# Down products of 22 more expert steps as three fp32r matmuls, with every engine's queue reordered

## The diff under test

The constant that says from which step on the down product is split goes from 36 to 14. With it the weighed tiles of steps 14 to 35 get a cast (`act_high`) and a subtraction (`act_low`), and their `down` takes the branch with three fp32r matmuls. The low parts of the down weights (`dn_low`, with `dn_high` on ScalarE) are made earlier, spread up to the weighing of step 23. The queues of all engines are put in another order from the start to step 41; no instruction but those of the split is added or removed. The functions themselves stay as they are.

```diff
@@ -49,7 +49,7 @@
 EPS_IN, EPS_ATTN = 1e-5, 1e-14
 SRING = 3
 LAG = 4
-SPLIT_FROM = 36
+SPLIT_FROM = 14
 WARM = 19
 RING = 4
 GU = 2 * P
...
@@ -349,11 +349,11 @@
             for r in range(2):
                 sp.dma_start(mask_add[r * half_p:(r + 1) * half_p].rearrange("p t s -> p (t s)"),
                              mask_pairs[r].partition_broadcast(half_p)).then_inc(ld_mask, 16)
+            rows(2, CH, ld_x)
             swapped(0, 1, ld_swap0)
             rows(1, 2, ld_x1)
+            context(2, CH, ld_c)
             columns(1, 2, ld_xt[1])
-            context(2, CH, ld_c)
-            rows(2, CH, ld_x)
             columns(2, CH, ld_xt[2])
             swapped(1, CH, ld_swap)
             sp.dma_start(vec_row[:], vec.partition_broadcast(P)).then_inc(ld_vec, 16)
...
-            add_beta(2)
+            inverse_root(3, 1)
             normalise_probs(15)
-            add_beta(3)
-            inverse_root(3, 1)
+            inverse_root(1, 2)
+            add_b2(2)
             split_lo(3)
-            inverse_root(1, 2)
+            dn_low(0)
             split_lo(4)
             split_lo(5)
-            split_lo(6)
-            add_b2(2)
             inverse_root(1, 3)
-            dn_low(0)
             inverse_root(2, 2)
-            dn_low(1)
             weigh(4)
+            add_beta(3)
             weigh(5)
             weigh(6)
             weigh(7)
+            inverse_root(3, 2)
             weigh(8)
             weigh(9)
             weigh(10)
+            add_b2(3)
+            split_lo(6)
             weigh(11)
-            add_b2(3)
-            inverse_root(3, 2)
             weigh(12)
+            inverse_root(2, 3)
             weigh(13)
             weigh(14)
+            split_lo(7)
             weigh(15)
             weigh(16)
+            dn_low(1)
             weigh(17)
-            inverse_root(2, 3)
+            dn_low(2)
             weigh(18)
             weigh(19)
             weigh(20)
-            dn_low(2)
+            inverse_root(3, 3)
             dn_low(3)
             weigh(21)
             weigh(22)
-            inverse_root(3, 3)
             weigh(23)
-            split_lo(7)
+            dn_low(4)
             weigh(24)
+            split_lo(8)
             weigh(25)
             weigh(26)
             weigh(27)
-            split_lo(8)
             weigh(28)
             weigh(29)
             weigh(30)
-            dn_low(4)
             weigh(31)
             weigh(32)
             weigh(33)
...
             gate(12)
+            dn_high(2)
             gate(13)
-            normalise(3, 2)
+            dn_high(3)
             gate(14)
-            split_hi(7)
+            take_xm(2)
+            split_hi(8)
+            normalise(2, 3)
+            dn_high(4)
             gate(15)
             gate(16)
+            mT_high(2)
             gate(17)
-            dn_high(3)
-            dn_high(4)
+            act_high(14)
+            act_high(15)
+            act_high(16)
             gate(18)
             gate(19)
             gate(20)
-            take_xm(2)
-            mT_high(2)
-            normalise(2, 3)
+            act_high(17)
             gate(21)
+            act_high(18)
+            act_high(19)
             gate(22)
             gate(23)
+            normalise(3, 3)
+            act_high(20)
             gate(24)
+            act_high(21)
+            act_high(22)
+            act_high(23)
+            take_xm(3)
             gate(25)
-            normalise(3, 3)
-            take_xm(3)
-            split_hi(8)
             gate(26)
+            act_high(24)
+            mT_high(3)
             gate(27)
             router_sigmoid(1)
+            act_high(25)
             gate(28)
+            act_high(26)
             gate(29)
+            act_high(27)
+            act_high(28)
             gate(30)
             gate(31)
             gate(32)
+            act_high(29)
+            act_high(30)
+            act_high(31)
             gate(33)
-            mT_high(3)
             gate(34)
+            act_high(32)
+            act_high(33)
             gate(35)
             gate(36)
+            act_high(34)
             gate(37)
+            act_high(35)
             act_high(36)
-            copy_out(0)
             act_high(37)
-            copy_out(1)
             gate(38)
             gate(39)
+            gate(40)
+            gate(41)
+            copy_out(0)
             act_high(38)
-            gate(40)
             act_high(39)
-            gate(41)
+            copy_out(1)
 
             for n in range(42, N):
                 gate(n)
...
@@ -1405,49 +1427,71 @@
             statistics(2, 3)
             gate_up(14)
             gate_up(15)
+            residual(3)
+            statistics(3, 3)
             gate_up(16)
+            mT_low(2)
             gate_up(17)
             gate_up(18)
+            act_low(14)
+            act_low(15)
+            act_low(16)
             gate_up(19)
             gate_up(20)
-            mT_low(2)
-            residual(3)
-            statistics(3, 3)
+            take_logits(2)
             gate_up(21)
+            act_low(17)
+            act_low(18)
+            act_low(19)
             gate_up(22)
-            take_logits(2)
             gate_up(23)
+            act_low(20)
+            act_low(21)
+            act_low(22)
             gate_up(24)
+            act_low(23)
             gate_up(25)
+            act_low(24)
+            take_logits(3)
+            mT_low(3)
             gate_up(26)
-            take_logits(3)
             gate_up(27)
+            act_low(25)
             bias_scores(1)
             group_scores(1)
             gate_up(28)
-            keep_groups(1)
+            act_low(26)
             gate_up(29)
+            act_low(27)
+            act_low(28)
             gate_up(30)
             gate_up(31)
+            keep_groups(1)
             gate_up(32)
-            keep_experts(1)
-            combine(1)
+            act_low(29)
+            act_low(30)
             gate_up(33)
             gate_up(34)
-            mT_low(3)
+            keep_experts(1)
+            act_low(31)
+            act_low(32)
+            act_low(33)
             gate_up(35)
             gate_up(36)
+            combine(1)
+            gate_up(37)
+            act_low(34)
+            act_low(35)
             act_low(36)
-            gate_up(37)
+            gate_up(38)
             take_combine(1)
+            gate_up(39)
+            gate_up(40)
             act_low(37)
-            gate_up(38)
-            gate_up(39)
             act_low(38)
-            gate_up(40)
-            act_low(39)
             add_out(0)
             gate_up(41)
+            act_low(39)
 
             for n in range(42, N):
                 gate_up(n)
...
@@ -1883,53 +1928,52 @@
             down(14)
             down(15)
             down(16)
-            route(2)
-            down(17)
             up(21)
             up(22)
+            up(23)
+            down(17)
             down(18)
+            up(24)
+            turn_xm(3)
             down(19)
             down(20)
-            up(23)
-            up(24)
             up(25)
             up(26)
-            down(21)
-            turn_xm(3)
             up(27)
             route(3)
+            down(21)
             down(22)
             down(23)
             up(28)
             up(29)
             down(24)
             down(25)
-            down(26)
-            down(27)
             up(30)
             up(31)
             up(32)
+            down(26)
+            down(27)
+            down(28)
             up(33)
             up(34)
-            down(28)
             down(29)
             down(30)
+            up(35)
+            up(36)
             down(31)
             down(32)
-            turn_combine(1)
-            up(35)
-            up(36)
+            down(33)
             up(37)
-            down(33)
+            up(38)
+            up(39)
             down(34)
             down(35)
-            up(38)
-            up(39)
+            turn_combine(1)
             up(40)
+            up(41)
             down(36)
+            down(37)
             turn_out(0)
-            up(41)
-            down(37)
 
             for n in range(42, N):
                 if n == last_of(0) + LAG + 4:
```

More of the change, by code:

```diff
@@ L525, in _ @@
             normalise_probs(0)
+            mask_context(2)
+            subtract_max(2)
+            normalise_probs(1)
             inverse_root(0, 1)
-            normalise_probs(1)
-            bias_row_2()
-            subtract_max(2)
+            inverse_root(0, 2)
+            mask_context(3)
+            normalise_probs(2)
             subtract_max(3)
-            add_beta(0)
-            inverse_root(0, 2)
-            normalise_probs(2)
             subtract_max(4)
+            subtract_max(5)
             normalise_probs(3)
-            subtract_max(5)
             normalise_probs(4)
@@ L555, in _ @@
             subtract_max(9)
```

(311 more changed lines are left out.)

76 lines of the change are left out of this document (32 added, 44 removed).

## The computation

```python
def reference(x, ctx, mask, ...):
    x = x + xattn(layernorm(x), ctx, ctx, mask, Wq, Wk, Wv, Wo, W1, b1, W2, b2, gamma, beta)
    x = x + ffn(layernorm(x), router_w, bias, gate_w, up_w, down_w, sh_gate_w, sh_up_w, sh_down_w)
    return x

def ffn(x, ...):                       # x: 2048 x 128
    topk_idx, tw = route(x, router_w, bias)         # 2 of 4 groups, then 4 of 16 experts
    combine = (one_hot(topk_idx, 16) * tw[..., None]).sum(1)
    h = einsum('td,edf->etf', x, gate_w)
    u = einsum('td,edf->etf', x, up_w)
    y = einsum('etf,efd->etd', silu(h) * u, down_w)
    routed = einsum('etd,te->td', y, combine)
    return routed + silu(x @ sh_gate_w) * (x @ sh_up_w) @ sh_down_w
```

## Where the time went without the edit

| what | value |
|---|---|
| median of three runs | 295.8 us (295.69 to 295.83) |
| span of the profiled execution | 295.2 us |
| PE busy | 288.6 us (98%) |
| DVE busy | 179.9 us (61%) |
| ACT busy | 160.9 us (54%) |
| POOL busy | 183.7 us (62%) |
| chain that ended last | PE 87%, DVE 5%, issue 3%, DMA 2% |
| a weighing (POOL, L507), mean of 64 | 1489 ns |
| waits of PE in the whole trace | 3.0 us, the longest 1.4 us at the start |

### One profiled run, no edit

The page is one execution under the profiler, slowest core; times in us unless marked ns, Lnnn a source line. Parts: engine busy times, 40 slices in busy tenths (PEclk is TensorE's granted clock), DMA queues, the critical chain, the costliest instruction groups (busy, mean ns, idle before and its releaser), DMA issues.

```text
span 295.2 us, 4566 instructions
## 1 busy us (share of the span) xinstructions
PE 288.6 (98%) x1458; PEld 211.3 (72%) x1458; DVE 179.9 (61%) x477; ACT 160.9 (54%) x297; POOL 183.7 (62%) x167
## 2 busy tenths in 40 slices
PE   7999999999999999999999999999999999999995
PEld 7564667756877678866766666757668888888884
DVE  0818854646865676777464347387855756566662
ACT  2555677577479566955634352744164555546451
POOL 2125777456747577262777778766606787878781
PEclk9999999999999999999999999999999999999999
DMA  5799800000030000300662323330027236324101
GB/s 188 260 263 249 286 6 1 0 2 0 3 107 0 3 1 2 107 0 10 246 244 80 142 74 120 120 118 2 0 74 278 85 142 211 108 111 143 71 2 71
DMA packets 9575, 29.01 MB, mean 98 GB/s; under 512 B 1232, under 2 KB 2256, under 8 KB 9424
## 3 DMA queue, kind: packets, MB, share of 16 engines
q1 hardware_dynamic: 8688, 27.15, 27.6%
q10 hardware_dynamic: 864, 1.57, 1.6%
HBM read 27.54 MB, written 1.18 MB: 97 GB/s over the span
## 4 chain that ended last, share of the span: by engine, by line
PE 87%; DVE 5%; issue 3%; DMA 2%; ACT 1%; POOL 1%; ACTq 0%; DVEq 0%; POOLq 0%
PE bank L1470 16%; PE bank L1471 15%; PE bank L1472 15%; PE bank L1553 10%; PE bank L1680 9%; PE bank L1541 6%; PE bank L1513 5%; PE bank L1522 3%; PE bank L1582 3%; PE bank L1575 3%; DMA w_in<-in_w_attn 2%; PE bank L1604 1%; PE bank L1595 1%; PE bank L1568 1%; PE bank L1686 1%
## 5 line engine op out<-in xcount | busy, mean ns | idle before, releaser
L507 POOL TENSOR_TENSOR k_T<-x_T,k_T 128x512 f32<-128x512 f32 x64 | 94.7, 1489 | 41.2 <-DVE x_T L1241 31.2
L772 ACT ACTIVATE x_T<-bank 128x512 f32<-128x512 f32 x72 | 42.7, 598 | 69.4 <-PE bank L1472 68.3
L1241 DVE TENSOR_TENSOR x_T<-bank,x_T 128x512 f32<-128x512 f32 x64 | 43.8, 689 | 50.6 <-ACT x_T L772 27.6
L1470 PE MATMUL bank<-mT_hi,we_hi 128*128 128x512 f32 x144 | 62.6, 435 | 0.1
L1471 PE MATMUL bank<-mT_lo,we_hi 128*128 128x512 f32 x144 | 56.9, 395 | 0.0
L1472 PE MATMUL bank<-mT_hi,we_lo 128*128 128x512 f32 x144 | 56.8, 395 | 0.0
L1680 PE MATMUL bank<-k_T,w_in 128*128 128x512 f32 x74 | 34.7, 594 | 0.0
L1470 PEld LDWEIGHTS bank<-mT_hi,we_hi 128*128 128x128 f32 x144 | 27.1, 188 | 9.7 <-issue 3.8
L1553 PEld LDWEIGHTS bank<-vo,o_T 128*128 128x128 f32 x256 | 30.2, 192 | 4.2 <-issue 3.0
L1471 PEld LDWEIGHTS bank<-mT_lo,we_hi 128*128 128x128 f32 x144 | 27.1, 188 | 8.2 <-issue 2.9
L1553 PE MATMUL bank<-vo,o_T 128*128 128x128 f32 x256 | 31.8, 278 | 0.0
(11 more groups left out here) (131 smaller groups left out, 498.4 us busy)
## 6 DMA issues: line engine op xcount, KB each, us to landing
k_T<-comb_dram SPq DMA_DIRECT2D x32, 512.0 KB, 3.7
w_in<-in_w_gu SPq DMA_DIRECT2D x3, 768.0 KB, 4.6
w_in<-in_w_dn SPq DMA_DIRECT2D x1, 1152.0 KB, 19.0
w_in<-in_w_attn ACTq DMA_DIRECT2D x4, 256.0 KB, 5.5
w_in<-in_w_attn SPq DMA_DIRECT2D x2, 512.0 KB, 8.4
ctx_swap<-in_ctx_in SPq DMA_DIRECT2D x2, 384.0 KB, 15.7
out_x<-ctx_all SPq DMA_DIRECT2D x3, 256.0 KB, 4.7
x_all<-in_x SPq DMA_DIRECT2D x2, 256.0 KB, 6.9
```

The source lines that it names most:

```text
L507: pool.tensor_tensor(act[n % 4], s_u[n % 2], comb[u % RING][:, c % 2 * CW:(c % 2 + 1) * CW], ALU.mult).then_inc(weighed_ready, 1)
L772: a.activation(silu[n % 2], h_bank[n % 2][:], ACT.Silu).then_inc(silu_ready, 1)
L1241: v.tensor_tensor(into, u_bank[n % 2][:], silu[n % 2], ALU.mult).then_inc(s_u_ready, 1)
L1470: pe.matmul(dst, w_hi, m_hi, start=start, stop=False)
```

## Expected

TensorE was taken to bound the kernel as long as it stays fed: 3.4 us less TensorE time, 0.6 us allowed for stalls, nothing for the reordering, giving 293.0 us, 8 times in 10 between 290.8 and 296.2 us.

## On the chip

Slower: a run takes 2.6% more time than it did.

The changed kernel takes 303.55 us (median, 302.63 to 304.21), the kernel before 295.75 us in the same comparison: a ratio of 1.0261, 95% interval 1.0235 to 1.0286. It is 7.8 us slower, where 2.8 us faster was forecast.

The account below looks back on a forecast made before the run.

Parts of the forecast that it names:

- 3.4 us less TensorE time: Steps 14 to 35: 22 down products, each 0.855 us as two fp32 records, become three fp32r matmuls of 0.699 us together.
- 0.6 us of stalls: Allowance for VectorE, with much of the second routing crowded into the last third of the stretch from 150 to 210 us.
- the new order of all queues: Reordering of the attention queues: given nothing, as TensorE was almost without idle time there on the page.
- the bound: Where the change acts, 150 to 210 us: TensorE is busy almost throughout, so its streaming sets the time while fed.
- 682 ns each: Steps 14 to 35: 22 added subtractions on VectorE, 15.0 us in all, said to lie off the path setting the end.
- VectorE's share: From 150 to 210 us: VectorE's work was to go from 35.4 us of 60 to 50.4 of some 56.5.
- 1489 ns on the mean: Weighings on GpSimd, 1489 ns each on the page, were to stay below the two microseconds of a step.
- The other side: Second routing: VectorE or the longer chain, held by late buffers, stalls TensorE about 5 us; 297.4 us; slower with 0.16.

## Afterwards

### Why the prediction of a faster kernel was wrong

The forecast was 293.0 us against 295.8 us before, from 3.4 us less TensorE time in 22 down products and 0.6 us of stalls; the kernel took 303.55 us, 2.6% more than before. The main cause is that the 22 subtractions which split the weighed tiles read two tiles from SBUF and are held while GpSimd works, mostly at its weighings, and hold it: with an operation of the same length that reads one tile in their place, in an otherwise unchanged kernel, the time went to 297.23 us (the ratio from 1.0261 to 1.0059, 6.0 us). The second cause is the new order of all queues, which the forecast put at nothing. In parts, by ratios to the kernel before: the new order +3.4 us, three fp32r matmuls in place of an fp32 product -2.6 us, VectorE's work for the subtractions +0.9 us, their block with GpSimd +6.0 us; together 7.7 us.

- **TensorE was taken as the bound, and time saved on it as time of the kernel.** That held only as long as it was fed. With the new order but without the subtractions the split kernel took 296.36 us and without the split 298.74 us: 2.4 us between the medians and 2.6 us by the ratios, of the 3.4 us that the distances of matmul starts had given. The rest is about the 0.9 us that TensorE waits in the first of these two kernels, and not in the second, for one SiLU and one product. The price of the matmuls was read rightly (fp32r ones start every 0.233 us, a record of fp32 costs 0.428 us).
- **The subtractions were put off the critical path at 682 ns each, with 0.6 us of stalls. This is the step that failed by most.** The 682 ns came from 33 subtractions of which 30 start 0.16 us ahead of a weighing and the other three meet none, so that none is held. In the new steps they stand alone or in clumps of two and three, and ten of the 22 come up while GpSimd is at work, eight of these at a weighing; the 17 between 170 and 216 us took 1062 ns in the median and up to 1779 ns. TensorE waited 3.1 us for them directly and 2.1 us for SiLUs and products; with the one-input operation 0.2 and 0.9 us of these waits were left. This view of the changed kernel shows the longest, and the weighing that it sits behind:

```profile
188.98 1.78 DVE L1268 TENSOR_TENSOR act_lo<-k_T,act_hi 128x512 fp32r<-128x512 f32 x1
...
188.43 1.77 POOL L507 TENSOR_TENSOR k_T<-x_T,k_T 128x512 f32<-128x512 f32 x1 [0.54 <-issue]
```

  The weighing ends at 190.20 us, the subtraction at 190.76 us. The Trainium skill, "SBUF — State Buffer", section "Who interferes with whom", states that a VectorE instruction with two SBUF inputs contends with a GpSimd instruction that reads SBUF, since its second input comes through an interface that the two share, and that a reduction never does. The runs agree: subtractions up to 1779 ns, 22 reductions in the same places between 673 and 689 ns, and the 64 products, which read one input from PSUM, at most 693 ns.
- **VectorE's share was read as room.** In the stretch that had been 150 to 210 us it was to have 50.4 us of work in some 56.5 us, with 0.6 us of stalls. With all that work but one SBUF input TensorE waited 0.2 us for it; the share of busy time did not decide, the overlap with GpSimd did. VectorE was called the engine nearest to full, with 16.68 us of the last 20; GpSimd, the engine that it then met, had shown 17.53 us of 20 from 170 to 190 us. The stall term was off by a factor of more than ten: the block and the work cost some 6.9 us.
- **The weighings were taken at 1489 ns on the mean.** The mean hid two kinds: 1.30 us alone, 1.67 us behind a subtraction. That difference stood in the trace of the kernel before, and it was the sign that the two engines hold each other up.
- **The new order was given nothing, since TensorE had almost no idle time in the trace of the kernel before. This step failed too.** It costs 3.4 us by itself (298.74 us against 295.39 us), as much as the whole saving: without any of the new subtractions the changed kernel still took 296.36 us. In it TensorE waits 1.7 us for two adds of the attention stage which stand behind a norm and a routing block in VectorE's queue, and the last routing operation ahead of the second add is itself held behind GpSimd (1.32 us). With these two adds moved ahead the ratio fell from 1.0115 to 1.0053, but the intervals overlap and a new wait of 1.1 us took their place, so what this loss consists of stays open.
- **The other side was named, but too weakly.** A stall of VectorE through the second routing was put at about 5 us, with 297.4 us in all and a chance of 0.16 for slower. Of the 5.2 us that TensorE waited for subtractions, SiLUs and products about half (2.6 us) lay there, behind 200 us; the other half came before it, and the cause was not the one named.

It was not the length of the chain or the buffers in the new order: without the subtractions, but with the casts and all waits for them, the kernel was within 0.3% of the one before (1.0027). In the old order the chain counted too: with the queues of the kernel before and each cast and subtraction put in two steps behind, the kernel took 311.4 us, and still 306.59 us with one-input operations. By the queues the down products stood too close behind, and around its long waits TensorE's clock fell to the lower level (0.83 of full on the mean from 190 to 210 us in either run).

### What to carry to other kernels

The mean duration of an instruction holds for the neighbours it had: before pricing a VectorE operation that reads two SBUF tiles beside GpSimd work, look at the shortest, median and longest of both, and at which of the two starts first. A spread in the plain instruction of the other engine (here 1.30 and 1.67 us for the same weighing) shows a block that costs nothing yet. When two engines must meet, look for the order that holds the one with slack: here a weighing held to 1.67 us in a step of 2.08 us cost nothing, and subtractions held on the engine that feeds TensorE cost 6.0 us. An order of the new steps in which every subtraction starts first and no chain gets longer was not tried. And a new order of the queues needs a term of its own in the sum.

### What the runs showed of the hardware

Small VectorE operations are held too, and one SBUF input does not always spare them. The negation of four means per partition reads a single SBUF tile and takes 0.17 us (at 161.15 us in the changed kernel). It took 0.98 us when it started behind a weighing, and ended just behind it, at 170.28 against 170.25 us:

```profile
168.97 1.28 POOL L507 TENSOR_TENSOR k_T<-x_T,k_T 128x512 f32<-128x512 f32 x1
169.30 0.98 DVE L1075 TENSOR_SCALAR neg_mean<-mean_var 128x4 f32<-128x4 f32 x1
```

The kernel before has such a case too, 0.98 us at 179.44 us beside a split of weights on GpSimd. The reductions and the products above were not held, so it depends on the operation as well as on the inputs. From the kernel with the new order alone, GpSimd and VectorE in the first routing, by their start:

```profile
120.16 0.26 DVE L1194 TENSOR_TENSOR k_T<-k_T 128x96 f32<-128x96 f32 x1
...
121.51 1.27 POOL L487 TENSOR_TENSOR we_lo<-w_in,we_hi 128x512 fp32r<-128x512 f32 x1
121.56 1.30 DVE L1196 TENSOR_TENSOR k_T<-k_T 128x32 f32<-128x32 f32 x1
...
125.12 1.26 POOL L497 TENSOR_TENSOR dn_lo<-w_in,key_room 128x512 fp32r<-128x512 f32 x1 [2.33 <-ACT o_T L703]
125.20 1.32 DVE L1219 TENSOR_TENSOR k_T<-k_T 128x128 f32<-128x128 f32 x1
126.56 0.29 DVE L1127 TENSOR_TENSOR ctx_all<-bank,ctx_all 128x128 f32<-128x128 f32 x1
```

An operation of 32 columns takes 1.30 us where one of 96 columns takes 0.26 us: it starts 0.05 us behind a GpSimd operation and ends just behind it, at 122.86 against 122.78 us. The second pair is the same, and the last line is the add for which TensorE then waits 1.1 us: an operation that takes 0.29 us elsewhere on this shape was held for about 1.0 us just ahead of it.

In the kernel with the split in the old order TensorE's granted clock fell: it was 0.83 of full on the mean from 190 to 210 us, a stretch in which TensorE was busy for 13.88 us of 20 and waited 2.48 and 3.58 us at a time. Behind the longer of these waits it was 0.50, the lower of its two levels (1.2 GHz), and then full again (2.4 GHz), with TensorE busy all the time:

```profile
190.00:210.00 20.00, 13.88 (x59) 10.67 (x58) 13.07 (x25) 9.42 (x16) 10.91 (x8) 0.83 0.19 66
206.00:209.00 3.00, 3.00 (x8) 2.32 (x9) 0.00 (x0) 0.23 (x1) 0.82 (x1) 0.50 0.03 8
209.00:212.00 3.00, 3.00 (x14) 2.44 (x13) 2.17 (x4) 2.22 (x5) 1.51 (x1) 1.00 0.00 0
```

The first matmul after the longer wait took 0.76 us, the one after the wait of 2.48 us 0.47 us. The changed kernel's waits, 0.8 us at the longest in the expert steps, left the clock at full.
